# The ternary weight pass moved from a stage of its own into the attention loop, and fewer row copies per head pair

## The edit

Stage W is gone as a stage. Its work is now a Python generator, `w_units`, whose steps are placed by `drain_w(n)` at points of the attention loop: 4 steps after `e2diag`, 4 after the norms of k, 2 (pairs 0 to 3) or 3 (pairs 4 to 7) after each group, and 2 after each query block. A piece is 512 columns instead of 1024, in staging tiles of its own, so there are 128 pieces for the sums (two steps each) and 128 for the ternary weights (three steps each). The thresholds are computed between pairs 3 and 4.

The set-up of a pair copies 4 single rows and one block of 2 rows by DMA in place of 12 single rows and one block of 6; the alpha rows are filled in by two DVE operations from a small tile `a4`, which is made once. `rhs6m` and `rhs6p` are zeroed once. The loads of the biases `bv` and `bo` go from stage A to the stages that use them, and the 13 DMAs of `lhsT6` are issued later in stage A.

```diff
+    def w_units():
+        c.wait(ve, "vh_mm", c.val("vh_mm"))
+        c.inc(ve.memset(wsum[:, 0:2], 0.0), "wsz")
...
+        yield
+        for (win, sumcol, npieces) in ((wup_in, 0, NPC_UP), (wdn_in, 1, NPC_DN)):
+            for i in range(npieces):
+                half = (i % 2) * WP
+                dtag = "d_ws" if i % 2 == 0 else "d_wsB"
+                c.wait(sy, "ws_abs", max(0, c.val("ws_abs") - 1))
+                c.dinc(sy.dma_start(out=wstg[:, half:half + WP],
+                                    in_=win[:, i * WP:(i + 1) * WP]), dtag)
+                yield
+                c.wait(sc, dtag)
+                c.wait(sc, "ws_add", c.val("ws_add"))
+                c.inc(sc.activation(wabs, wstg[:, half:half + WP], AF.Abs,
+                                    accum_out=wsum[:, 4 + (i % 2):5 + (i % 2)]), "ws_abs")
+                c.wait(ve, "ws_abs")
+                c.inc(ve.tensor_add(wsum[:, sumcol:sumcol + 1], wsum[:, sumcol:sumcol + 1],
+                                    wsum[:, 4 + (i % 2):5 + (i % 2)]), "ws_add")
+                yield
+        w_state["stats_done"] = True
+        yield
+        for (win, wtscr, thcol, npieces) in ((wup_in, wup_t_scr, 0, NPC_UP),
+                                             (wdn_in, wdn_t_scr, 1, NPC_DN)):
+            for i in range(npieces):
+                c.wait(sy, "wt_abs", max(0, c.val("wt_abs") - 2))
+                c.dinc(sy.dma_start(out=wstg[:, half:half + WP],
+                                    in_=win[:, i * WP:(i + 1) * WP]), dtag)
+                yield
+                c.wait(sc, dtag)
+                c.wait(sc, "wt_g", c.val("wt_g"))
+                c.wait(sc, "wt_m", c.val("wt_m"))
+                c.inc(sc.activation(wabs, wstg[:, half:half + WP], AF.Abs), "wt_abs")
+                c.inc(sc.activation(wsgn, wstg[:, half:half + WP], AF.Sign), "wt_abs")
+                yield
+                c.wait(ve, "wt_abs")
+                c.wait(ve, "w_tcp", 1)
+                c.inc(ve.tensor_single_scalar(wmask, wabs, thr[:, thcol:thcol + 1],
+                                              ALU.is_gt), "wt_g")
+                c.wait(ve, "wt_g")
+                c.wait(ve, otag, c.val(otag))
+                c.inc(ve.tensor_mul(wtout[:, half:half + WP], wsgn, wmask), "wt_m")
+                c.wait(gp, "wt_m")
+                c.dinc(gp.dma_start(out=wtscr[:, i * WP:(i + 1) * WP],
+                                    in_=wtout[:, half:half + WP]), otag)
+                yield
...
     for p in range(NP):
         hA, hB = 2 * p, 2 * p + 1
+        if p == NP // 2:
+            while not w_state["stats_done"]:
+                next(wgen)
...
+            c.wait(te, "ws_add")
+            c.inc(te.matmul(ps[0:1, 0:2], ones_row[:, 0:1], wsum[:, 0:2],
+                            start=True, stop=True), "w_smm")
...
+            c.inc(sc.activation(thr[:, 0:2], ps[0:128, 512:514], AF.Copy), "w_tcp")
+            c.wait(te, "w_tcp")
+            w_state["thr_done"] = True
...
-        for (dstrow, srct, srcrow) in (
-                (0, Mb, 0 + hA), (1, Mb, 32 + hA), (2, Ab, 0 + hA), (3, Ab, 0 + hA),
-                (4, Ab, 32 + hA), (5, Ab, 32 + hA),
-                (8, Mb, 0 + hB), (9, Mb, 32 + hB), (10, Ab, 0 + hB), (11, Ab, 0 + hB),
-                (12, Ab, 32 + hB), (13, Ab, 32 + hB)):
+        for (dstrow, srcrow) in ((4, 0 + hA), (5, 32 + hA), (12, 0 + hB), (13, 32 + hB)):
             c.dinc(gp.dma_start(out=rhs6m[dstrow:dstrow + 1, :],
-                                in_=srct[srcrow:srcrow + 1, :]), "d_r6")
-        c.dinc(gp.dma_start(out=rhs6m[64:70, :], in_=rhs6m[8:14, :]), "d_r6")
+                                in_=Mb[srcrow:srcrow + 1, :]), "d_r6")
+        c.dinc(gp.dma_start(out=rhs6m[68:70, :], in_=rhs6m[12:14, :]), "d_r6")
+        c.wait(ve, "d_r6", c.val("d_r6"))
+        c.wait(ve, "sc_mm", c.val("sc_mm"))
+        c.inc(ve.tensor_scalar(rhs6m[0:4, :], rhs6m[0:4, :], 0.0, a4[0:4, hA:hA + 1],
+                               ALU.mult, ALU.add), "r6a")
+        c.inc(ve.tensor_scalar(rhs6m[64:68, :], rhs6m[64:68, :], 0.0, a4[64:68, hB:hB + 1],
+                               ALU.mult, ALU.add), "r6a")
...
         c.inc(sc.activation(e2diag[:, 128:256], R_relu, AF.Exp, scale=neg2a[:, hB:hB + 1]), "e2d")
+        drain_w(4)
...
         c.inc(ve.reduce_max(smalls[0:1, 9:10], smalls[0:1, 0:QCOL], axis=AX.X), "kn_m")
+        drain_w(4)
...
                 pending = (ptb, kc0, kc1)
+                drain_w(2 if p < NP // 2 else 3)
             emit_pv(*pending)
...
             c.dinc(gp.dma_start(out=attn_scr[hB, qb], in_=pt0[0:64, 512:1024]), "d_at")
+            drain_w(2)
```

More of the change, by code:

```diff
@@ L27 @@
              "nb_a", "nb_b"],
-    "g_sc": ["al_e", "al_a", "al_h", "al_lb", "mb_hi", "jr_h", "tr_cp",
+    "g_sc": ["al_e", "al_a", "al_h", "al_lb", "ab_h", "ab_lb", "mb_hi", "jr_h", "tr_cp",
              "q_h", "k_h", "c_s", "c_cp", "e2d", "exp",
@@ L35 @@
     "g_ve": ["con_v", "con_r", "al_n", "al_h2", "al_r", "al_l2", "mb_f",
-             "mb_lo", "ab_p", "ab_n", "r6n", "jr_1", "jr_l",
+             "mb_lo", "ab_z", "ab_h2", "ab_l", "ab_l2", "r6n", "r6z", "jr_1", "jr_l",
              "tr_3", "b_vv", "b_ov", "bqsv", "bksv",
@@ L39 @@
              "r_rf", "xn_t1", "xn_f", "xn_lo", "wq_l", "wk_l", "q_l",
-             "k_l", "q_sq", "k_sq", "qn_m", "kn_m", "c_m", "c_n", "nr_a", "nr_b", "at_a",
+             "k_l", "q_sq", "k_sq", "r6a", "qn_m", "kn_m", "c_m", "c_n", "nr_a", "nr_b", "at_a",
              "at_b", "pt_fix", "vh_1", "wv_sp", "wo_sp", "c_sp", "wt_g",
@@ L44 @@
     "g_gp": ["d_l6", "d_r6", "d_at", "s_w", "rh_d", "r_rsd",
-             "r_rfd"],
+             "r_rfd", "ab_d"],
     "g_sy": ["d_x", "d_al", "d_al2", "d_bv", "d_bo", "d_wv", "d_wq", "d_wk",
@@ L138, in build_program @@
     Mb = nc.alloc_sbuf_tensor("Mb", [128, T], BF16).ap()
-    Ab = nc.alloc_sbuf_tensor("Ab", [128, T], BF16).ap()
     R_relu = nc.alloc_sbuf_tensor("R_relu", [128, 128], F32).ap()
@@ L142, in build_program @@
     tiny_bf = nc.alloc_sbuf_tensor("tiny_bf", [16, 8], BF16).ap()
-    arow = nc.alloc_sbuf_tensor("arow", [128, 64], F32).ap()
+    arow = nc.alloc_sbuf_tensor("arow", [128, 96], F32).ap()
+    a4 = nc.alloc_sbuf_tensor("a4", [128, 16], F32).ap()
     neg2a = nc.alloc_sbuf_tensor("neg2a", [128, 16], F32).ap()
@@ L150, in build_program @@
     bk_bf = nc.alloc_sbuf_tensor("bk_bf", [128, 256], BF16).ap()
-    bv_bf = nc.alloc_sbuf_tensor("bv_bf", [128, 2 * D], BF16).ap()
-    bo_bf = nc.alloc_sbuf_tensor("bo_bf", [128, 2 * D], BF16).ap()
     e2diag = nc.alloc_sbuf_tensor("e2diag", [128, 256], F32).ap()
@@ L186, in build_program @@
     jrows3 = salloc(phA, "jrows3", [128, T], BF16)
-    bstageA = salloc(phA, "bstageA", [128, 2 * D], F32)
     c.dinc(sy.dma_start(out=x_res, in_=x_in), "d_x")
     c.dinc(sy.dma_start(out=alpha_c[0:H, 0:1], in_=alpha_in[0:H, 0:1]), "d_al")
-    c.dinc(sy.dma_start(out=bstageA[0:1, 0:D], in_=bv_in), "d_bv")
-    c.dinc(sy.dma_start(out=bstageA[0:1, D:2 * D], in_=bo_in), "d_bo")
     c.inc(gp.iota(iota16, pattern=[[1, T]], base=0, channel_multiplier=0,
@@ L220, in build_program @@
     c.inc(ve.tensor_sub(Mb[32:32 + H, :], scrA[0:H, 0:T], Mb[0:H, :]), "mb_lo")
[L221 to L245, removed]
     c.dinc(sy.dma_start(out=arow[0:1, 0:H],
@@ L260, in build_program @@
     c.inc(sc.activation(neg2a[:, 0:H], ps[0:128, 0:H], AF.Copy), "tr_cp")
[L262 to L265, removed]
+    c.inc(ve.memset(arow[0:1, 64:96], 0.0), "ab_z")
+    c.wait(sc, "tr_2")
+    c.wait(sc, "ab_z")
+    c.inc(sc.activation(jrows[0:1, 0:H], arow[0:1, 32:32 + H], AF.Copy), "ab_h")
+    c.wait(ve, "ab_h")
+    c.inc(ve.tensor_copy(arow[0:1, 64:64 + H], jrows[0:1, 0:H]), "ab_h2")
+    c.wait(ve, "ab_h2")
+    c.inc(ve.tensor_sub(arow[0:1, 16:16 + H], arow[0:1, 32:32 + H], arow[0:1, 64:64 + H]), "ab_l")
+    c.wait(sc, "ab_l")
+    c.inc(sc.activation(jrows[0:1, 0:H], arow[0:1, 16:16 + H], AF.Copy), "ab_lb")
+    c.wait(ve, "ab_lb")
+    c.inc(ve.tensor_copy(arow[0:1, 80:80 + H], jrows[0:1, 0:H]), "ab_l2")
+    c.wait(gp, "ab_l2")
+    for r, src0 in ((0, 64), (1, 64), (2, 80), (3, 80)):
+        c.dinc(gp.dma_start(out=a4[r:r + 1, 0:16], in_=arow[0:1, src0:src0 + 16]), "ab_d")
+    c.dinc(gp.dma_start(out=a4[64:68, 0:16], in_=a4[0:4, 0:16]), "ab_d")
+    c.wait(ve, "ab_l2")
+    c.inc(ve.memset(jrows[0:1, :], 1.0), "jr_1")
+    c.wait(sc, "con_g")
+    c.wait(sc, "jr_1")
+    c.inc(sc.activation(jrows2[0:1, :], iota16[0:1, :], AF.Copy), "jr_h")
+    c.wait(ve, "jr_h")
+    c.inc(ve.tensor_sub(jrows3[0:1, :], iota16[0:1, :], jrows2[0:1, :]), "jr_l")
+    c.wait(gp, "jr_1")
+    c.wait(gp, "jr_l")
+    for r in (4, 5, 12, 13):
+        c.dinc(gp.dma_start(out=lhsT6[r:r + 1, :], in_=jrows[0:1, :]), "d_l6")
+    for r in (0, 2, 8, 10):
+        c.dinc(gp.dma_start(out=lhsT6[r:r + 1, :], in_=jrows2[0:1, :]), "d_l6")
+    for r in (1, 3, 9, 11):
+        c.dinc(gp.dma_start(out=lhsT6[r:r + 1, :], in_=jrows3[0:1, :]), "d_l6")
```

(100 more changed lines are left out.)

## The computation

```python
xn = layernorm(x)
q, k, v = split_heads(xn @ qkv_w.T + qkv_b)
logits = q @ k.T / sqrt(64) - softplus(decay_alpha)[h] * abs(i - j)
s = (softmax(logits) @ v) @ out_w.T + out_b

def ternary_linear(x, w):
    a = mean(abs(w))
    w_t = sign(w) * (abs(w) > 0.5 * a)
    return (x / (rms(x) + 1e-8)) @ w_t.T

g = silu(ternary_linear(gelu(ternary_linear(xn, w_up)), w_down))
out = x + s * g
```

## Baseline

| | |
|---|---|
| time, median of 2 runs | 6460.76 us (6438.49 to 6483.04) |
| time of the profiled execution | 6414.09 us |
| its span on the slowest core | 6412.5 us |
| spans of the 8 cores | 6351.6 to 6412.5 us |
| PE busy | 3910.3 us (61%) |
| DVE busy | 1029.1 us (16%) |
| ACT busy | 1163.4 us (18%) |
| 512 KB weight transfer of stage W, issue to landing | 3.3 us |
| PE busy in 480 to 800 us, and in 800 to 1120 us | 38.82 us and 62.71 us of 320 each |
| PE busy in 1440 to 4000 us (attention) | 1759.69 us of 2560 |

### One profiled run, no edit

One profiled execution on the slowest core, in us unless ns is written; L12 is line 12 of the kernel. 1 busy time (PEld: TensorE's weight loads), 2 busy tenths in 40 slices (PEclk: granted clock), 3 DMA queues, 4 the chain that ended last, 5 costly groups with the idle time before them and its releaser, 6 DMA issues.

```text
span 6412.5 us, 39883 instructions; the slowest of 8 cores (6351.6 to 6412.5 us)
## 1 busy us (share of the span) xinstructions
PE 3910.3 (61%) x14646; PEld 1268.4 (20%) x14646; DVE 1029.1 (16%) x1249; ACT 1163.4 (18%) x1167; POOL 303.9 (5%) x576
## 2 busy tenths in 40 slices
PE   4092003857857677576675875838566666556887
PEld 0030001212212122121221211203221212112333
DVE  2510131111111111111111111111111111110111
ACT  1102451211202212122121221210022122220000
POOL 0000010000000000000000000000011111110000
PEclk8596556878877787787787877868798889888878
DMA  1003561000000000000000000011200000004222
GB/s 53 23 4 118 172 203 38 4 7 5 4 9 4 7 4 5 9 2 9 4 5 9 2 7 6 4 43 63 86 31 28 32 28 31 28 36 138 92 92 94
DMA packets 68148, 246.56 MB, mean 38 GB/s; under 512 B 15774, under 2 KB 15806, under 8 KB 66038
## 3 DMA queue, kind: packets, MB, share of 16 engines
q1 hardware_dynamic: 38454, 167.81, 7.9%
q0 software_dynamic: 29504, 76.21, 3.4%
HBM read 167.79 MB, written 75.50 MB: 38 GB/s over the span
## 4 chain that ended last, share of the span: by engine, by line
PE 59%; DMA 15%; DVE 11%; ACT 9%; issue 6%; ACTq 0%; DVEq 0%; SPq 0%; POOLq 0%; POOL 0%
PE ps L717 15%; PE ps L901 5%; PE ps L903 4%; PE ps L992 4%; PE ps L994 4%; PE ps L687 3%; PE ps L706 3%; DMA attn_scr<-pt 2%; PE ps L926 2%; PE ps L522 2%; PE ps L524 2%; PE ps L526 2%; PE ps L689 2%; PE ps L688 2%; DMA pt<-wup_in 2%
## 5 line engine op out<-in xcount | busy, mean ns | idle before, releaser
L717 PE MATMUL ps<-pt,v_hat 128*65 128x512 f32 x2048 | 965.8, 618 | 0.0
L745 ACT ACTIVATE pt<-ps,negc 128x2048 f32<-128x2048 f32 x256 | 503.7, 1967 | 1083.1 <-PE ps L706 901.1
L992 PE MATMUL ps<-h_ahi,wt_dn 128*128 128x512 bf16 x1024 | 420.8, 411 | 136.2 <-DMA h_alo<-h_scr_lo 136.2
L901 PE MATMUL ps<-xn_hi,wt_up 128*128 128x512 bf16 x1024 | 457.8, 447 | 28.7 <-DMA wt_up<-wup_t_scr 25.7
L903 PE MATMUL ps<-xn_lo,wt_up 128*128 128x512 bf16 x1024 | 454.7, 444 | 0.0
L994 PE MATMUL ps<-h_alo,wt_dn 128*128 128x512 bf16 x1024 | 420.4, 411 | 0.0
L512 PE MATMUL ps<-ones_bf,bq_bf 1*128 1x512 bf16 x32 | 13.9, 434 | 638.5 <-ACT e2diag L581 638.5
L717 PEld LDWEIGHTS ps<-pt,v_hat 128*65 128x65 f32 x2048 | 272.5, 142 | 550.6 <-issue 550.6
L926 PE MATMUL ps<-h2b,ones_row 128*1 128x512 f32 x256 | 134.7, 608 | 401.8 <-ACT h2b L923 401.8
L687 PE MATMUL ps<-q_hi,k_hi 64*128 64x512 bf16 x1024 | 227.5, 439 | 205.3 <-ACT pt L745 127.4
L912 ACT ACTIVATE hful<-hpre 128x512 f32<-128x512 f32 x128 | 80.5, 629 | 820.7 <-DVE hpre L908 820.6
(11 more groups left out here) (210 smaller groups left out, 3731.9 us busy)
## 6 DMA issues: line engine op xcount, KB each, us to landing
pt<-wup_in SPq DMA_DIRECT2D x64, 512.0 KB, 3.3
pt<-wdn_in SPq DMA_DIRECT2D x64, 512.0 KB, 3.3
h_scr_hi<-hhi POOLq DMA_DIRECT2D x128, 128.0 KB, 2.0
h_scr_lo<-hlo POOLq DMA_DIRECT2D x128, 128.0 KB, 2.0
h_ahi<-h_scr_hi SPq DMA_DIRECT2D x4, 4096.0 KB
h_alo<-h_scr_lo SPq DMA_DIRECT2D x4, 4096.0 KB
wup_t_scr<-wtout POOLq DMA_DIRECT2D x32, 256.0 KB, 2.3
wdn_t_scr<-wtout POOLq DMA_DIRECT2D x32, 256.0 KB, 2.3
```

Of the source, the lines that this page charges most:

```text
L717: c.inc(te.matmul(ps[0:65, b * 512:(b + 1) * 512], vrr[:, kc, h, 0:65], ptb[:, pcol:pcol + 512], start=(kc == 0), stop=(kc == KC - 1)), "p ...
L745: c.inc(sc.activation(ptb, ps[0:128, 0:2048], AF.Exp, bias=negc[:, 0:1]), "exp")
L901: c.inc(te.matmul(ps[0:128, b * 512:(b + 1) * 512], wt, xh, start=(dc == 0), stop=False), "up_mm0")
L992: c.inc(te.matmul(ps[0:128, b * 512:(b + 1) * 512], wt, hh, start=(hc == 0), stop=False), "dn_mm0")
```

## Timing with the edit

The kernel now needs 5.9% less time.

The changed kernel takes 6037.04 us (median of 11 runs), the kernel before 6408.49 us (median of 10 runs). The ratio is 0.9405, 95% interval 0.9365 to 0.9445: 6% faster, 381 us by that ratio. Medians are over all executions, and ratios leave out the slow ones, in which the cores of one die showed a lower granted clock. The profiled execution has a span of 6050.7 us on its slowest core, against 6412.5 us.

What follows compares the result with a forecast made beforehand. It took TensorE to be held back by the weight pass and the set-up of each head pair. Sum: -468 - 120 + 220 = -368 us, so about 6090 us, between 5960 and 6210.

Steps and rivals of the forecast that it cites:

- The weight pass as a stage: Stage before attention, ACT work from 521.6 to 985.0 us with TensorE idle: all of it leaves the path, about -468 us.
- The set-up of a pair: Before each pair's q projection, 13 chained DMAs: eight fewer, two DVE operations more, about -15 us a pair, -120 us in all.
- The work that attention can't hide: Weight work moved into attention: 90 us in groups, 50 us in first groups and 70 us at starts of pairs come back.
- Groups: Attention's 256 groups: a 512-column Abs fits, Abs and Sign after DVE mask and product miss by about 1 us; 90 us.
- First groups of the blocks: The 32 first groups in attention, with no V product to hide weight steps behind: 50 us come back.
- Starts of pairs: Weight steps at the starts of pairs in attention: about 4.5 us twice in each, 70 us come back.
- Bias loads and zeroing: The moved bias loads and the zeroing were to add 10 us to the kernel.
- The way to end slower: In attention, scores wait for every earlier step; 256 groups expose load and Abs, 670 us: about 6670 us. Slower by over 2%: 0.02.

## Looking back

### Why the prediction was right in its sum, and which of its terms were not

Main cause of the result. As a stage of its own the weight pass kept TensorE idle for 480 us between the V projection and attention; with the pass moved into attention this stretch is 12 us, a gain of 469 us. Shorter set-ups of the pairs gain a further 116 us in attention (3250.3 to 3134.0 us with that part alone). Against this, attention pays 215 us for the weight work (3353.4 us, against 3138.7 us with the weight pass taken out). Nearly all of that price, 203 us, comes from waits on shared semaphores and not from the work itself (20 to 40 us of it are matmuls that ran longer at a lower granted clock): with the weight steps counted on two semaphores of their own, and their work and order unchanged, attention took 3150.3 us and the kernel 0.9012 of before (0.8885 to 0.9139). These times are from one profiled execution of each kernel; by the fastest executions of the two, the waits cost 190 us.

The weight pass as a stage. Forecast: all of it leaves the path, about -468 us, read from ACT work between 521.6 and 985.0 us and the last piece behind it; measured -468.7 us for the stretch between V and attention. The step holds because TensorE had nothing else to do there and attention started only behind it. That the two agree to a microsecond is luck, as the stretches aren't the same: the measured one also has the new zeroing in it, about 4 us.

The set-up of a pair. Forecast -15 us a pair, -120 us; measured -15.5 us a pair and -124 us in the set-ups with this part alone. The reading was the chain of waits: 13 DMAs, one every 2.07 us, right ahead of the q projection. DMA: Bandwidth & Descriptors of the Trainium skill, section "Anatomy of one DMA — SWDGE (gpsimd) path", says that a DMA has a fixed cost of about 2.0 us whatever its size, mostly for the confirmation of its landing. The trace agrees: a copy of one row takes 1.6 us and 0.5 us to the next one's start, and the block of six rows took 2.08 us, so the number of copies counted far more than their bytes.

The work that attention can't hide. The prediction put 210 us for it, and 215 us came. That the sum came so close is luck, as its terms missed by up to 57 us in both directions. A block is one query block with its eight groups, four to a pair of heads:

- Groups: 90 us forecast for all 256. The six inner group intervals of every block alone cost 89 us. That Abs and Sign behind the DVE mask and product miss the V product, by about 1 us, was right in kind and sized too small: 1.50 us (7.23 against 5.73 us at the full clock). It occurred in five of the 14 blocks that had ternary steps, where the steps happened to fall in that order. That an Abs of the sums fits beside the V product failed: groups of pairs 0 to 3, which carry the sums, went from 6.22 us with no weight pass to 6.41 us, because Abs also waited for the diagonal fix. With the DVE steps on a semaphore of their own these groups went back to 6.22 us.
- First groups of the blocks, which have no V product to hide behind: 50 us forecast, 17 us measured.
- Ends of the blocks, from the scores of the eighth group on: no term of their own in the forecast, 57 us measured. This is the largest miss. The last V product waits for the weight steps as well, and two more steps lie ahead of the next block.
- Starts of pairs: 70 us forecast, 52 us measured (26 us in set-ups, 26 us in q and k).

The cause that the prediction gave, ACT work too long to fit beside the V product, is not the one that the runs show. Exp, Abs and Sign take 1.97, 0.62 and 0.62 us, and with the weight steps on semaphores of their own the next scores started 3.58 us after a V product of 3.65 us, without idle time.

Bias loads and zeroing, 10 us forecast: about 9 us measured. The stretch between V and attention was 7.3 us with the old set-up put back, which needs no zeroing, and 11.7 us in the changed kernel: 4.4 us for the zeroing. From the last product of attention to the first load of the output weights it is 10.1 us instead of 5.8, as the bias `bo` is now loaded there: 4.3 us. Neither is part of the 12.6 us by which the output projection rose, nor are the 15.7 us of the up projection the change's: both rises lie for the most part in two cores each, at a lower granted clock, and in the six experiments these stages took 342.0 to 349.7 us and 1172.6 to 1177.4 us, against 339.2 and 1175.1 us before. What is left in the output projection, 3 to 10 us, stays open.

The way to end slower. The prediction said that if each group exposed its load and Abs, 670 us would come back. The condition, scores that wait for every step placed ahead of them, is real, but the load was placed one group earlier and had landed: loads were waited for 11 us in all, on a piece that takes 2.6 us. Other slow ends were not met either. Abs and Sign between two exp brought no more table loads of ACT, 28 in both kernels. ScalarE: Activation LUTs of the Trainium skill, section "Table sets: the hidden batching unit", says that abs is part of every set; the count of 28 agrees.

What the prediction did not see is that nearly all of this price was avoidable, 203 of 215 us. It took the order of waits as given by the work (exp, then mask, then Abs), where the order came from the counters, although it named the shared semaphores in its way to end slower.

### What to carry to other kernels

An engine's idle time can take in a whole stage nearly for free (here, with semaphores of their own, 12 us in attention for 469 us won), but only if the moved steps wait for, and are waited for by, nothing but their own data. Where all work of an engine counts on one semaphore, a step put into a loop is waited for by everybody behind it; look in the trace for waits of a consumer on a producer whose tile it doesn't read, and give the guest steps counters of their own. And a chain of small DMAs ahead of a stage was priced here by their number (2.07 us each): replace single-row copies by a compute operation where one can make the row.

### What the runs showed of the hardware

The guest work disturbed attention's operations hardly at all. Exp took 1967 ns before, with the weight pass inside, and without it, and the V product of a group at full clock 3.65 us, with the core's DMA traffic at up to 51 GB/s in attention's slices instead of up to 9.

Halving the pieces did not halve the transfers: 512 KB took 3.3 us to land and 256 KB 2.6 us.

Attention's granted clock took little notice of the idle stage ahead of it. TensorE ran at 0.504 (the 1.2 GHz level) in W, and attention's mean behind it was 0.792 and, with the set-up part alone, 0.803; without such a stage ahead it was 0.785 to 0.802 in the other kernels. Inside attention the clock is back at its upper level (2.4 GHz) only after the first groups of a block. What stands before them is the normalisation of the block before or the norms of k, in which TensorE does little. With the weight steps on semaphores of their own, in the first block of pair 1, the granted clock was 0.50 from 1028.8 to 1044.8 us and 1.00 from 1046.1 to 1074.7 us: the scores of the first three groups start 7.7 and 9.6 us apart and all later ones 5.73 us.
